# Token distance of the depooling: the negative branch made on ScalarE, the maximum taken straight from the count

### What is the reference?

```
logp  = full((bsz, plen), -0.001)
dt    = -log(-expm1(logp))                 # one constant, DT
a, u  = exp(-dt), dt * exp(logp) * (h_patch / dt)
s     = associative_scan(aR * aL, uL * aR + uR)
plug  = clip(cumsum(boundary_mask) - 1, 0, plen - 1)
out   = s[arange(bsz)[:, None], plug] + h  # h = rmsnorm(x) @ W_in.T + b_in
```

### What was edited?

ScalarE makes -32 * plug + 32 * s for both halves into `dist` (new function `minus`), with a new column `scol32` as bias; VectorE then makes max(plug - s, dist) in one instruction for each half. ScalarE's `minus(0)` stands ahead of `y_high(0, 0)`, and `minus(c + 1)` between `square(c + 1, 2)` and `y_high(c + 1, 0)`. In VectorE's loop `y_low(c + 1, 0)` and two of the `ctx_scale` go ahead of `distance`; at the start `distance(0)` stays where it was, directly behind `patch(0)`.

```diff
+        scol32 = m.sb("scol32", [P, 2])
...
+        def both(tile):
+            return tile.rearrange("p (b t) -> p b t", b=2)
...
+                def minus(c):
+                    act.wait_ge(plug_ready, c + 1)
+                    if c:
+                        act.wait_ge(m_split, c)
+                    for h in range(2):
+                        a(both(dist[:, h, :]), plug[0:TT, :, :], ACT.Identity, scale=-32.0, bias=scol32[0:TT, h:h + 1]
+                          ).then_inc(neg_ready, 1)
+
                 def matrix(c):
-                    act.wait_ge(dist_ready, c + 1)
+                    act.wait_ge(dist_ready, 2 * c + 2)
...
                     a(wh[:, k, :], wland[:, k, :], ACT.Copy, scale=gres[:, k:k + 1]).then_inc(w_hi, 1)
+                minus(0)
                 y_high(0, 0)
...
                     square(c + 1, 2)
+                    minus(c + 1)
                     y_high(c + 1, 0)
...
                 def distance(c):
-                    if c:
-                        dve.wait_ge(m_split, c)
                     for h in range(2):
-                        own.step(v.tensor_scalar(dist[:, h, :].rearrange("p (b t) -> p b t", b=2),
-                                                 plug[0:TT, :, :], scol[0:TT, h:h + 1], None, ALU.subtract))
-                    own.wait()
-                    v.scalar_tensor_tensor(out=dist[:, :, :], in0=dist[:, :, :], scalar=-32.0, in1=dist[:, :, :],
-                                           op0=ALU.mult, op1=ALU.max).then_inc(dist_ready, 1)
+                        dve.wait_ge(neg_ready, 2 * c + h + 1)
+                        v.scalar_tensor_tensor(out=both(dist[:, h, :]), in0=plug[0:TT, :, :], scalar=scol[0:TT, h:h + 1],
+                                               in1=both(dist[:, h, :]), op0=ALU.subtract, op1=ALU.max).then_inc(dist_ready, 1)
...
-                    own.step(v.tensor_scalar(plug[:, :, :], plug[:, :, :], -1.0, 0.0, ALU.add, ALU.max))
-                    own.wait()
+                    if q:
+                        dve.wait_ge(neg_ready, 2 * q)
+                    v.tensor_scalar(plug[:, :, :], plug[:, :, :], -1.0, 0.0, ALU.add, ALU.max).then_inc(plug_ready, 1)
+                    dve.wait_ge(plug_ready, q + 1)
...
                 own.step(v.tensor_scalar(scol[:, 1:2], scol[:, 0:1], float(TT), None, ALU.add))
+                own.wait()
+                own.step(v.tensor_scalar(scol32[:, :], scol[:, :], 32.0, None, ALU.mult))
...
                         patch(c + 1)
+                        y_low(c + 1, 0)
+                        ctx_scale(c + 1, 0)
+                        ctx_scale(c + 1, 1)
                         distance(c + 1)
-                        y_low(c + 1, 0)
-                        for n in range(NT):
-                            ctx_scale(c + 1, n)
+                        ctx_scale(c + 1, 2)
+                        ctx_scale(c + 1, 3)
```

More of the change, by code:

```diff
@@ L201, in rows @@
             return d[name][CH * c + TT * n:CH * c + TT * (n + 1), :]
+        plug_ready, neg_ready = m.sem("plug_ready"), m.sem("neg_ready")
+        def both(tile):
+            return tile.rearrange("p (b t) -> p b t", b=2)
         with nc.Block() as block:
```

### What did one profiled run look like?

The page is one execution under the profiler, slowest core; times in us unless marked ns, Lnnn a source line. Parts: engine busy times, 40 slices in busy tenths (PEclk is TensorE's granted clock), DMA queues, the critical chain, the costliest instruction groups (busy, mean ns, idle before and its releaser), DMA issues. The chain is left out here.

```text
span 2691.4 us, 46057 instructions
## 1 busy us (share of the span) xinstructions
PE 2539.8 (94%) x16219; PEld 2367.6 (88%) x16219; DVE 1798.6 (67%) x2963; ACT 1353.1 (50%) x2358; POOL 461.1 (17%) x741
## 2 busy tenths in 40 slices
PE   5899999989999999999999999999999887998689
PEld 4688889989999999999999999999999765997567
DVE  8777775347767767666677677776666665239864
ACT  5421112345555555555555555555555545347764
POOL 3110100001111111111111111111111165016000
PEclk8899999999999999999999999999999898999889
DMA  7512233452222232222232222232222142112553
GB/s 198 189 63 92 81 102 109 136 160 78 75 76 75 82 102 77 80 81 68 83 112 70 82 73 75 77 108 81 80 69 82 36 135 77 30 34 93 227 153 113
DMA packets 199927, 256.51 MB, mean 95 GB/s; under 512 B 12140, under 2 KB 165740, under 8 KB 199781
## 3 DMA queue, kind: packets, MB, share of 16 engines
q1 hardware_dynamic: 191588, 247.25, 30.8%
q10 hardware_dynamic: 8192, 7.35, 0.8%
HBM read 204.74 MB, written 49.81 MB: 95 GB/s over the span
## 5 line engine op out<-in xcount | busy, mean ns | idle before, releaser
L1400 ACT ACTIVATE p_p<-psum,p_negm 112x751 f32<-112x751 f32 x256 | 224.8, 884 | 314.5 <-DVE p_negm L1505 314.5
L1482 DVE TENSOR_TENSOR p_kt<-psum,p_kt 64x376 fp32r<-64x376 f32 (+1 forms) x256 | 140.1, 547 | 208.1 <-ACT p_kt L1379 206.2
L1296 POOL TENSOR_TENSOR p_hold<-p_rinv 112x1 f32<-112x1 f32 x256 | 49.5, 193 | 1338.8 <-DVE p_rinv L1512 1338.8
L1517 DVE TENSOR_TENSOR p_pt<-psum,p_pt 125x448 fp32r<-125x448 f32 (+1 forms) x384 | 226.9, 618 | 15.4 <-ACT p_pt L1408 11.8
L1297 POOL TENSOR_SCALAR p_p<-p_p,p_rinv 112x751 f32<-112x751 f32 x256 | 234.2, 915 | 0.0
L1505 DVE TENSOR_REDUCE p_negm<-psum 112x1 f32<-112x751 f32 x256 | 227.4, 928 | 9.6 <-issue 4.9
L133 PE MATMUL psum<-kv_wh,p_ch 128*125 128x256 f32 x768 | 223.8, 291 | 0.9 <-DVE p_kt L1482 0.9
L133 PE MATMUL psum<-kv_wh,kv_ch 128*125 128x256 f32 x768 | 219.2, 285 | 3.1 <-DVE p_kt L1482 3.1
L135 PE MATMUL psum<-kv_wh,kv_cl 128*125 128x256 f32 x768 | 215.9, 281 | 0.0
L134 PE MATMUL psum<-kv_wl,p_ch 128*125 128x256 f32 x768 | 215.9, 281 | 0.0
L135 PE MATMUL psum<-kv_wh,p_cl 128*125 128x256 f32 x768 | 215.9, 281 | 0.0
(11 more groups left out here) (296 smaller groups left out, 7493.7 us busy)
## 6 DMA issues: line engine op xcount, KB each, us to landing
kv_land<-in_ctx_t SPq DMA_DIRECT2D x256, 376.0 KB, 3.3
p_q<-scratch_qT SPq DMA_DIRECT2D x64, 224.0 KB, 3.7
p_sq<-in_w_q SPq DMA_DIRECT2D x24, 384.0 KB, 3.6
scratch_wdq<-p_st SPq DMA_DIRECT2D x24, 384.0 KB, 2.6
scratch_upT<-all_y_all SPq DMA_DIRECT2D x10, 896.0 KB, 5.0
kv_wland<-in_wkv SPq DMA_DIRECT2D x8, 1024.0 KB, 8.9
p_ctxn<-in_ctx SPq DMA_DIRECT2D x8, 896.0 KB, 8.6
kv_x<-scratch_x SPq DMA_DIRECT2D x14, 512.0 KB, 3.7
```

The costliest lines, as they stand in the source:

```text
L1400: nc.scalar.activation(p[:, n % 4, 0:MK], psum[0:TT, 2 * i:2 * i + 2, :].rearrange("p a n -> p (a n)")[:, 0:MK], ACT.Exp, bias=negm[:, n % ...
L1482: ins = v.tensor_tensor(kt_[DH:P, 1 - par, 2 * j + e, t0:t1], bank[DH * e:DH * (e + 1), 0:t1 - t0], f(kt_[0:DH, 1 - par, 2 * j + e, t0:t1] ...
L1517: v.tensor_tensor(half_of_p(rows, h, c, 1), turned(rows, c), f(half_of_p(rows, h, c, 0)), ALU.subtract).then_inc(at_done, 1)
```

### How long did it take before?

| | |
|---|---|
| median of 3 runs | 2687.4 us (2682.5 to 2689.78) |
| the profiled execution's own time | 2693.22 us |
| its span in the trace | 2691.4 us |
| PE, DVE, ACT, POOL busy over the span | 94%, 67%, 50%, 17% |
| mean granted clock of TensorE | 0.974 |
| depooling phase | the first 118 us or so |

### What was expected?

It took a circle through ScalarE, not TensorE, to bound the depooling; 2.6 us at the start plus 1.3 us for each of two passes (2.6 us) made 5.2 us, giving 2692.5 us, range 2686 to 2698 us.

### What happened to the run time?

The kernel needs nearly the same time, 0.21% more.

| | before | after |
|---|---|---|
| median time | 2686.82 us, 20 runs (2682.5 to 2693.15) | 2693.34 us, 20 runs (2689.59 to 2698.56) |
| ratio to before, 95% interval | | 1.0021 (1.0015 to 1.0028) |
| the profiled execution's own time, and its span | 2693.22, 2691.4 us | 2693.52, 2691.7 us |
| statistics of the second chunk start | 27.90 us | 30.96 us (+3.06) |
| statistics of the third chunk start | 53.08 us | 56.97 us (+3.89) |

What follows compares the result with a forecast made beforehand.

Steps and rivals of the forecast that it cites:

- The start: First chunk: distance waits for ScalarE's weight casts until 22.25 us; low weight parts start at about 23.9, 2.6 us later.
- the two passes of the loop: Later chunks: ScalarE's added work of about 1.2 us costs 1.3 us in each pass feeding a later count, 2.6 us.
- the branch of the last chunk: Last chunk of the depooling: no charge, since only the two passes that feed a later count were charged.
- the last maximum: First chunk: VectorE's final maximum, 0.6 us after the 1.2 us negative branch, before the low weight parts.
- circle: Depooling chunk borders: statistics, GpSimd's scales, ScalarE's gapless row to the weights, VectorE's low part; ScalarE work added inside lengthens the chunk.
- VectorE's wait, right behind the count, for the high part: Chunk borders: VectorE waits for ScalarE's high part right after the count and loses its saving of about 0.7 us there.
- The saving: VectorE's distance per chunk: 1.9 us become two instructions of about 0.6 us, saving about 0.7 us.
- the circle might have slack: Strongest counter-case: VectorE's load alone sets the chunk, 0.7 us returns in each of three chunks, ending near 2685 us.
- the barrier passes the depooling's loss on whole: End of the depooling: the barrier hands the full 5.2 us to the later phases.

### Why was the prediction right?

The forecast was 2692.5 us, 5.2 us more than before, within a range of 2686 to 2698. Measured were 2693.34 us and a ratio of 1.0021 (1.0015 to 1.0028), and the depooling, read by itself, ended 5.11 us later: the first row statistics behind its barrier started at 123.75 and not at 118.64 us. Two causes of about equal size make this, and both were foreseen. One is a wait in the first chunk: VectorE, which works in program order, stands for 3.57 us until ScalarE, busy with the casts of the projection's weights, has made the negative branch, and the low parts of these weights and the next chunk's statistics stand behind it. With the first chunk alone put back, the depooling ended 2.79 us earlier; with the distance moved behind these low weight parts, and nothing else touched, 2.37 us earlier. The other cause is the loop of the later chunks, where the branch lengthens ScalarE's row of work: with the loop alone put back, the depooling ended 2.92 us earlier.

That 5.2 and 5.11 us lie so close is in part luck, since the terms erred both ways. The start cost 3.06 us where 2.6 were charged, the two passes of the loop 2.37 us where 2.6 were charged, and the branch of the last chunk, put at nothing, 0.56 us. From this sum of 5.99 us go 0.88 us that the kernel before lost to TensorE (0.35 us in the first pass, 0.53 us behind the last statistics) and the kernel with the loop alone put back did not.

The start. It was said that the low weight parts would begin at about 23.9 us, 2.6 us later; they began 3.06 us later (24.32 against 21.26). The step was right and its term 0.46 us too small. Its own numbers, the casts' end at 22.25 us, 1.2 us for the branch and 0.6 us for the last maximum, add up to 24.05 and not 23.9. One part was left out: the new column of biases at the head of the kernel and its waits move all that follows by 0.2 us (the weight casts started at 19.90 and not at 19.70). The other part is the pair of maxima, taken as 0.6 us behind the branch; they take 1.28 us together, and the first waited for the branch's first half, so that they ended 24.40 - 23.56 = 0.84 us behind it, 0.24 us more than taken. That instructions in a row overlap, by 0.17 us here, works the other way. With the first chunk put back the depooling ended 2.79 us earlier, all of what its statistics gained, so with the changed loop the later chunks have no slack to swallow it.

The loop. TensorE's operands are split into a high part, made on ScalarE, and a low part, made on VectorE. It was said that the row statistics, GpSimd's scales, ScalarE's unbroken row up to the depooling weights (the high part of what the distance gives) and VectorE's low part of them form a circle, and that 1.2 us of added ScalarE work would cost 1.3 us in each of two passes. The mechanism held. The passes, from one chunk's statistics to the next chunk's, grew by 0.83 us (25.18 to 26.01) and 1.19 us (23.16 to 24.35) against the kernel before; with the loop alone put back they were 24.83 and 23.16 us, so the changed loop costs 1.18 and 1.19 us. The second pass can be added up from the timelines:

| leg of the circle, second pass | before | after |
|---|---|---|
| statistics to ScalarE's first use of the scales | 8.78 us | 8.78 us |
| ScalarE's row, to the end of the weights | 12.67 us | 13.79 us |
| weights to VectorE's low part | 0.03 us | 0.25 us |
| low part to the next statistics | 1.68 us | 1.53 us |
| sum | 23.16 us | 24.35 us |

From the kernel before, the one wait that breaks ScalarE's row in its first pass, and the lines that end the second and the third leg of its second pass:

```profile
47.07 0.55 ACT L327 ACTIVATE p_yh<-psum 128x448 fp32r<-128x448 f32 x1 [0.23 <-PE psum L598]
...
73.58 0.95 ACT L344 ACTIVATE p_mh<-kv_dist 112x896 fp32r<-112x896 f32 x1
...
74.56 1.09 DVE L443 TENSOR_TENSOR p_ml<-kv_dist,p_mh 112x896 fp32r<-112x896 f32 x1 [0.36 <-ACT p_mh L344]
```

So ScalarE's row was not quite unbroken in the first pass: it waited 0.23 us for TensorE ahead of its second high part, and it does not in the changed kernel, nor with the loop alone put back. That is why the first pass seems to have grown less against the kernel before.

The branch lengthens two paths in this circle, and the prediction named both: ScalarE's row to the weights, and VectorE's wait, right behind the count, for the high part of the normalised rows. They are of nearly the same length. In the changed kernel VectorE starts the low part 0.25 us behind the weights without waiting for them, so its own row ends last. With ScalarE's branch moved behind that high part, VectorE got it 1.2 us earlier, but then waited 0.36 us for the weights, and the depooling ended only 0.14 us earlier: ScalarE's row alone adds 1.12 us to the second pass (23.16 to 24.28). With VectorE's order changed alone, and no branch on ScalarE, the second pass grew by 0.74 us (23.16 to 23.90). So removing either one alone leaves most of the loss.

The last chunk. Only the two passes that feed a later count were charged, so the branch of the last chunk stood at nothing, without a reason given. In the four profiled kernels that have it, the way from the last statistics to the end of the depooling took 42.43 us each time, and TensorE stood 0.21 to 0.46 us for ScalarE's normalised rows of the third tile; with the loop alone put back it took 41.87 us, without that wait. Here are the third tile's transposes, in the changed kernel and in the one with the loop alone put back:

```profile
100.88 0.60 PE L616 MATMUL psum<-all_ident,p_y 112*128 112x112 f32 x4 [0.46 <-ACT p_y L326]
```

```profile
98.10 0.55 PE L624 MATMUL psum<-all_ident,p_y 112*128 112x112 f32 x4
```

They start 11.64 and 11.21 us behind the start of the last count, at 89.24 and 86.89 us. Against the kernel before, with 42.40 us, these 0.56 us do not show, because TensorE was slow there for another reason, told in the last section.

The saving. VectorE was to save 0.7 us per chunk; from start to start the distance took 1.86 us before and takes 1.20 us after, 0.66 us less, but VectorE then waits for 2.9 us at each border, so nothing of it reaches the end. That the circle might have slack, and the time fall to 2685 us, did not come about. That the barrier passes the depooling's loss on whole agrees with the kernel's time, 4.0 to 7.5 us longer; the times show it no more sharply than that.

The Trainium skill bears on the sizes of the branch and of the maximum. The Trainium skill's page "ScalarE: Activation LUTs", section "What ACT_TABLE_LOAD costs", gives an activation with a per-partition bias about 280 ns and 0.833 ns per element, by which 448 elements are estimated at 653 ns; the trace has a median of 654 ns, so it agrees. The Trainium skill's page "VectorE: DVE Perf Modes", section "The perf-mode tier table (the rule you actually need)", gives an fp32 `tensor_scalar`, with one tensor, mode 2x and an fp32 `tensor_tensor`, with two, mode 1x; the new maximum, a `scalar_tensor_tensor` with two tensors, is not in that table. The trace goes the same way, though not by a factor of two, with 449 ns for the old subtraction and 678 ns for the new maximum, 448 elements each.

### What carries over to other kernels?

Work moved to an engine that is idle half the time costs its full time if it lands in an unbroken row of that engine which a loop of engines runs through (here 1.13 us more in the row cost 1.18 and 1.19 us a pass); look for the row between two waits, not at the engine's busy share. Where a new hand-over is made, put it in the consumer's program behind all that does not need it: one moved line was worth 2.4 of 5.1 us here. And read a change of 0.2% from starts within its own stage, because the unchanged work behind it took anything from 2562.7 to 2572.8 us in the seven profiles.

### What did the runs show of the hardware?

The end of the depooling is not a fixed distance behind the last statistics. At each border TensorE is idle for 2 to 5 us until VectorE's comparisons are done, and then runs for a while at the lower of its two levels, 1.2 and not 2.4 GHz: the granted clock was 0.66 from 85 to 90 us in the kernel before, and 1.00 from 90 to 95. Which work falls into that stretch differs. TensorE's timeline of the kernel before at the last border, with its count, the first tile's transposes and products, and the second tile's transposes:

```profile
84.17 1.31 PE L608 MATMUL psum<-p_eq,p_ones 125*128 125x448 bf16 x6 [3.11 <-DVE p_eq L458]
85.89 0.98 PE L598 MATMUL psum<-all_ident,p_y 112*128 112x112 f32 x4 [0.41 <-ACT p_y L320]
86.55 0.75 PE L133 MATMUL psum<-p_wh,p_yh 128*112 128x512 f32 x1
87.10 0.63 PE L134 MATMUL psum<-p_wl,p_yh 128*112 128x512 f32 x1
...
92.10 0.55 PE L598 MATMUL psum<-all_ident,p_y 112*128 112x112 f32 x4
```

and of the kernel with VectorE's order changed alone:

```profile
85.26 2.42 PE L610 MATMUL psum<-p_eq,p_ones 125*128 125x448 bf16 x6 [4.41 <-DVE p_eq L458]
87.47 0.83 PE L600 MATMUL psum<-all_ident,p_y 112*128 112x112 f32 x4
88.08 0.47 PE L133 MATMUL psum<-p_wh,p_yh 128*112 128x512 f32 x1
88.38 0.39 PE L134 MATMUL psum<-p_wl,p_yh 128*112 128x512 f32 x1
...
92.34 0.54 PE L600 MATMUL psum<-all_ident,p_y 112*128 112x112 f32 x4
```

In the first the count ran fast (1.31 us) and the products behind it slowly (0.63 us each); in the second the count took 2.42 us and the second product only 0.39 us. The granted clock of the stretches 84 to 86, 86 to 88 and 88 to 90 us was 0.99, 0.50 and 0.65 in the first and 0.66, 0.50 and 0.99 in the second, so there the slow stretch had come earlier, while TensorE still waited for the comparisons. From the start of this count to the second tile's transposes it took 7.93 us in the first and 7.08 us in the second, and to the first statistics behind the barrier 34.47 and 33.64 us: the difference arises in the slow stretch. With the loop alone put back the latter was 33.94 us. In the four kernels with ScalarE's branch in the loop it was 34.50 or 34.51 us, wherever the slow stretch fell, since there TensorE waits for ScalarE at the third tile. That is why the end of the depooling alone can hide up to 0.8 us of a delay, and the statistics' starts hide less, 0.35 us in the first pass here. Why the stretch began at another point of the work was not tried.
